# A mixture-of-experts layer behind attention: the experts' weights spread over partitions by DMAs instead of matmuls

## The edit

Each group's transposed weights (8 x 512) are written to DRAM and read back, one row broadcast to 128 partitions, into two buffers `wb`, two rows by SyncE's queue and six by ScalarE's. The matmuls with `pick`, ScalarE's copies and the high and low parts of the weights go. In every second pair of sequences the two sequences stand swapped on the partitions of `x_in` and in the columns of the placed queries, so that neighbouring pieces of a query row join to longer runs; x and the output move in four DMAs for each group. From the third group on the value projection is issued in two parts in neighbouring slots. The order of the work ahead of the first step differs, and more filler transposes stand there.

```diff
-    x_v = x.rearrange("(g r b) s d -> g (b s) r d", r=PAIRS, b=2)
+    x_v = x.rearrange("(g n q) s d -> g s q n d", n=PAIRS // 2, q=4)
-    o_v = out.rearrange("(g r b) s d -> g (b s) r d", r=PAIRS, b=2)
+    o_v = out.rearrange("(g n q) s d -> g s q n d", n=PAIRS // 2, q=4)
+    Q_SPREAD = 16 * 4 * 2
+    QUARTERS = [(half, odd_pair, 2 * odd_pair + (half + odd_pair) % 2) for half in range(2) for odd_pair in range(2)]
+    ROWS_MOVED = 16 * len(QUARTERS)
-    AHEAD = [..., (1, NORM1), (1, XN1), (0, V_OUT), (0, V_MOVE), (1, TURN_C), (1, K_OUT), (1, TURN_X), (1, Q_OUT)]
+    AHEAD = [..., (0, V_OUT), (1, NORM1), (0, V_MOVE), (1, TURN_C), (1, XN1), (1, K_OUT), (1, TURN_X), (1, Q_OUT)]
-        pick = sb("pick", [P, E, P], F32R)
-        w_round = sb("w_round", [P, PAIRS, E], F32R)
-        w_split = sb("w_split", [P, PAIRS, 2, E])
-        wT = sb("wT", [P, TOK], F32R)
-        wb = sb("wb", [P, TOK])
+        wT = sb("wT", [E, TOK])
+        w_dram = nc.dram_tensor("w_dram", [2, E, TOK], F32).ap()
+        wb = sb("wb", [P, 2, TOK])
...
# queries: one set of DMAs for q_hi, one for q_lo
-                    spread(sp, 0, q_rows_of, q_placed)
+                    spread_q(sp, 0, q_placed)
                     if begun(g, 2):
-                        spread(sp, 1, q_rows_of, q_placed)
+                        sp.wait_ge(q_lo_ready, g + 1)
+                        spread_q(sp, 1, q_placed)
+        def spread_q(eng, half, placed):
+            for part in (2 * half, 2 * half + 1):
+                for b in range(2):
+                    row = S * PARTS * DH * b + S * DH * part
+                    to = f32(q_rows[row:row + S * DH].rearrange("p j r m -> p j (r m)"))
+                    src = f32((q_hi, q_lo)[half][:, b, :, :].rearrange("p r k -> p (r k)"))
+                    if b:
+                        eng.dma_start(to.rearrange("p j (n m) -> p j n m", n=2)[:, :, :, SEQ:3 * SEQ], src).then_inc(placed, 16)
+                    else:
+                        for at, r, n in ((0, 0, 1), (7, 1, 1), (3, 2, 2)):
+                            eng.dma_start(to[:, :, SEQ * at:SEQ * (at + n)], src[:, SEQ * r:SEQ * (r + n)]).then_inc(placed, 16)
+        def of_quarter(rows, half, odd_pair):
+            return rows[SEQ * half:SEQ * (half + 1)].rearrange("p (n r) d -> p r n d", r=2)[:, odd_pair]
...
# loads of x and stores of out: four DMAs each
-                sp.dma_start(x_in[:, odd], x_v[g]).then_inc(x_loaded, 16)
+                for half, odd_pair, q in QUARTERS:
+                    sp.dma_start(of_quarter(x_in[:, odd], half, odd_pair), x_v[g][:, q]).then_inc(x_loaded, 16)
-                sp.dma_start(o_v[g], o_sb[:]).then_inc(stored, 16)
+                for half, odd_pair, q in QUARTERS:
+                    sp.dma_start(o_v[g][:, q], of_quarter(o_sb[:], half, odd_pair)).then_inc(stored, 16)
...
# the weights' broadcast: SyncE
+            def experts(g, odd, slot):
+                if slot == W_TURN + 2:
+                    sp.wait_ge(wT_ready, g + 1)
+                    sp.dma_start(w_dram[odd], wT[:]).then_inc(w_stored, 16)
+                    sp.wait_ge(w_stored, 16 * (g + 1))
+                    spread_weight(g, odd, 0)      # waits for prod_ready, E * g + e - 1, if begun(g)
+                    spread_weight(g, odd, 1)
# ScalarE
-            def spread_weight(g, e):
-                act.wait_ge(wb_made, E * g + e + 1)
-                if e or begun(g):
-                    act.wait_ge(prod_ready, E * g + e)
-                nc.scalar.copy(wb[:], p_y[:, (e + 1) % 2, :]).then_inc(wb_ready, 1)
+            def spread_weight(g, odd, e):
+                act.wait_ge(prod_ready, E * g + e - 1)
+                act.dma_start(wb[:, e % 2, :], w_dram[odd, e:e + 1, :].broadcast_to([P, TOK])).then_inc(wb_loaded[e % 2], 16)
             def experts(g, odd, slot):
-                if slot % CH == 2:
-                    if slot > CH:
-                        spread_weight(g, slot // CH - 1)
-                    elif begun(g):
-                        spread_weight(g - 1, E - 1)
+                if slot % CH == 3 and slot // CH >= 2:
+                    spread_weight(g, odd, slot // CH)
# VectorE: the product of expert e, from slot 4 (e + 1) + 3 to slot 4 (e + 2) + 1 (expert 1: 12)
-                dve.wait_ge(wb_ready, E * g + e + 1)
+                dve.wait_ge(wb_loaded[e % 2], 16 * (E // 2 * g + e // 2 + 1))
-                nc.vector.tensor_tensor(prod[:, e % 2, :], p_y[:, e % 2, :], wb[:], ALU.mult).then_inc(prod_ready, 1)
+                nc.vector.tensor_tensor(prod[:, e % 2, :], p_y[:, e % 2, :], wb[:, e % 2, :], ALU.mult).then_inc(prod_ready, 1)
-                    nc.vector.tensor_copy(w_round[:], w_norm[:]).then_inc(round_done, 1)
-                    nc.vector.tensor_copy(w_split[:, :, 0, :], f32(w_round[:]))
-                    nc.vector.tensor_tensor(w_split[:, :, 1, :], w_norm[:], f32(w_round[:]), ALU.subtract).then_inc(weights_ready, 1)
# GpSimd: the adds of acc two slots later each; the memset and two selects of `pick` are gone
# VectorE: q_hi written by three tensor_scalar (one before), q_lo by three (two before)
# TensorE
-                nc.tensor.matmul(p_y[:, (e + 1) % 2, :], pick[:, e, :], wT[:], start=True, stop=True).then_inc(wb_made, 1)
-                if c == 0 and (e or begun(g)):
-                    pe.wait_ge(wb_ready, E * g + e)
+                if c == 0 and (e >= 2 or begun(g)):
+                    pe.wait_ge(prod_ready, E * g + e - 1)
-            keep_busy(9)
+            keep_busy(13)
...
+                if begun(g, 2) and slot == V_OUT - 1:
+                    project_values(g, 0, PAIRS // 2)
                 if slot == V_OUT:
+                    project_values(g, PAIRS // 2 if begun(g, 2) else 0, PAIRS).then_inc(v_made, 1)
# and, in the first groups alone: keep_busy of 3, 8, 4 and 12 more transposes at four places
```

More of the change, by code:

```diff
@@ L237, in build @@
         wT_turned = sem("wT_turned")
-        round_done = sem("round_done")
         compared = sem("compared")
         wT_ready = sem("wT_ready")
-        wb_made = sem("wb_made")
-        wb_ready = sem("wb_ready")
+        w_stored = sem("w_stored")
+        wb_loaded = [sem(f"wb_loaded_{k}") for k in (0, 1)]
         up_done = sem("up_done")
@@ L322, in x_bank @@
         def x_bank(g):
-            return p_t[:] if begun(g) else p_y[:, 0, :]
+            return p_t[:] if begun(g, 2) else p_y[:, g, :]
         def o_bank(g, r):
@@ L333, in spread @@
                 for part in range(PARTS):
-                    row = 2 * PARTS * DH * s + PARTS * DH * b + DH * part
+                    row = S * PARTS * DH * b + S * DH * part + DH * s
                     to, src = rows_of(s, b, part, slice(row, row + DH))
@@ L338, in q_moves, with q_parts @@
         def q_moves(n):
-            return (S * n - min(n, 2)) * SPREAD
+            return (S * n - min(n, 2)) * Q_SPREAD
+        def spread_q(eng, half, placed):
[9 more added lines that the diff above has]
+                            eng.dma_start(to[:, :, SEQ * at:SEQ * (at + n)], src[:, SEQ * r:SEQ * (r + n)]).then_inc(placed, 16)
+        def q_parts(to, blocks, quarters):
+            return ((to[:, 0, 0:2, :], blocks[:, 0:8:7, :]), (to[:, 0, 2:4, :], blocks[:, 3:5, :]),
+                    (to[:, 1].rearrange("p (n r) k -> p n (r k)", r=2), quarters[:, :, SEQ:3 * SEQ]))
+        def of_quarter(rows, half, odd_pair):
+            return rows[SEQ * half:SEQ * (half + 1)].rearrange("p (n r) d -> p r n d", r=2)[:, odd_pair]
         def k_rows_of(s, b, part, rows):
             return k_rows[rows, :, s, :, :], (k_hi, k_lo)[part % 2]
-        def q_rows_of(s, b, part, rows):
-            return q_rows[rows, :, :, SEQ * b:SEQ * b + SEQ], (q_hi, q_lo)[part // 2]
         def begun(g, n=1):
@@ L429, in store @@
                 sp.wait_ge(out_ready, g + 1)
-                sp.dma_start(o_v[g], o_sb[:]).then_inc(stored, 16)
-            def experts(g, odd, slot):
+                for half, odd_pair, q in QUARTERS:
+                    sp.dma_start(o_v[g][:, q], of_quarter(o_sb[:], half, odd_pair)).then_inc(stored, 16)
+            def spread_weight(g, odd, e):
+                if begun(g):
+                    sp.wait_ge(prod_ready, E * g + e - 1)
+                sp.dma_start(wb[:, e % 2, :], w_dram[odd, e:e + 1, :].broadcast_to([P, TOK])).then_inc(wb_loaded[e % 2], 16)
+            def experts(g, odd, slot):
+                if slot == W_TURN + 2:
[4 more added lines that the diff above has]
+                    spread_weight(g, odd, 1)
                 if slot == OUT + 1 and begun(g):
@@ L517, in experts @@
             def experts(g, odd, slot):
-                if slot in (0, CH) and begun(g):
+                if slot in (2, CH + 2) and begun(g):
                     add(g - 1, E - 2 + slot // CH)
-                if slot % CH == 0 and slot // CH >= 3:
+                if slot % CH == 2 and slot // CH >= 3:
                     add(g, slot // CH - 2)
@@ L623, in drain @@
             def drain(g):
```

(70 more changed lines are left out.)

76 lines of the change are left out of this document (24 added, 52 removed).

## What the kernel has to compute

```python
x = x + A(layernorm(x), ctx)          # x, ctx: (128, 64, 128), float32
x = x + F(layernorm(x))
# A: qp, kp, vp = relu(. @ Wq.T), relu(. @ Wk.T), relu(. @ Wv.T), in 16 heads of 8
#    out = softmax(qp kp^T / sqrt(8)) vp, for each of the 128 sequences of 64 tokens and each head
# F: w = softmax(x @ router_w); the 4 largest of 8 are kept and divided by their sum
#    h_e = gelu_tanh(x @ up_w[e])       # 128 -> 512, 8 experts
#    out = sum over the kept e of w_e * (h_e @ down_w[e])
```

## Baseline

| | before |
|---|---|
| median of 3 runs, us | 1163.15 |
| profiled execution, us | 1155.69 |
| span of its profile, us | 1154.0 |
| TensorE matmul busy | 1110.8 us (96%) |
| VectorE busy | 958.2 us (83%) |
| ScalarE busy | 687.8 us (60%) |
| GpSimd busy | 691.4 us (60%) |
| mean granted clock of TensorE | 0.983 |
| DMA packets, bytes | 131199, 55.96 MB |
| queue filled by SyncE, share of 16 DMA engines | 38.4% |

### Its profile

The page is one execution under the profiler, slowest core; times in us unless marked ns, Lnnn a source line. Parts: engine busy times, 40 slices in busy tenths (PEclk is TensorE's granted clock), DMA queues, the critical chain, the costliest instruction groups (busy, mean ns, idle before and its releaser), DMA issues.

```text
span 1154.0 us, 18847 instructions
## 1 busy us (share of the span) xinstructions
PE 1110.8 (96%) x6076; PEld 928.2 (80%) x6076; DVE 958.2 (83%) x1939; ACT 687.8 (60%) x1111; POOL 691.4 (60%) x561
## 2 busy tenths in 40 slices
PE   4689999999999999999999999999999999999998
PEld 3678888887888888888887888888788888878876
DVE  6578898888889888888988889788888988887777
ACT  2246566566655666565566656566665665666665
POOL 6145574856558475664847656474755748466673
PEclk8689999999999999999999999999999999999999
DMA  8762434536242452614335362442635243250000
GB/s 159 123 91 38 42 35 52 48 46 64 34 53 31 55 52 46 65 25 51 37 55 56 47 52 32 52 42 50 61 42 49 34 55 44 47 46 10 1 10 10
DMA packets 131199, 55.96 MB, mean 48 GB/s; under 512 B 84384, under 2 KB 129824, under 8 KB 131104
## 3 DMA queue, kind: packets, MB, share of 16 engines
q1 hardware_dynamic: 129760, 53.18, 38.4%
q0 software_dynamic: 768, 1.07, 0.9%
q10 hardware_dynamic: 576, 0.52, 0.4%
HBM read 12.78 MB, written 4.19 MB: 15 GB/s over the span
## 4 chain that ended last, share of the span: by engine, by line
PE 87%; ACT 4%; DVE 3%; SPq 2%; issue 2%; DMA 1%; POOL 1%; DVEq 0%; POOLq 0%
PE p_u L932 10%; PE p_y L932 10%; PE p_u L934 10%; PE p_u L933 10%; PE p_y L934 9%; PE p_y L933 9%; PE p_m L1057 9%; PE p_s L1036 5%; PE p_s L1020 5%; PE p_y L1106 2%; SPq L336 2%; PE p_t L938 2%; ACT L571 2%; ACT probs L571 1%; PE p_t L934 1%
## 5 line engine op out<-in xcount | busy, mean ns | idle before, releaser
L525 POOL TENSOR_TENSOR h_lo<-h_full,h_hi 128x512 fp32r<-128x512 f32 x256 | 342.2, 1345 | 260.9 <-DVE h_hi L894 250.7
L616 ACT ACTIVATE h_full<-p_u 128x512 f32<-128x512 f32 x512 | 306.8, 599 | 314.5 <-PE p_u L934 303.6
L897 DVE TENSOR_TENSOR h_lo<-h_full,h_hi 128x512 fp32r<-128x512 f32 x256 | 225.0, 884 | 47.7 <-ACT h_hi L621 44.2
L932 PE MATMUL p_u<-x_hi,up_hi 128*128 128x512 f32 x512 | 215.9, 422 | 0.0
L932 PE MATMUL p_y<-h_hi,dn_hi 128*128 128x512 f32 x512 | 205.5, 401 | 1.8 <-POOL h_lo L525 0.6
L934 PE MATMUL p_u<-x_hi,up_lo 128*128 128x512 f32 x512 | 202.3, 395 | 0.0
L934 PE MATMUL p_y<-h_hi,dn_lo 128*128 128x512 f32 x512 | 201.8, 394 | 0.0
L933 PE MATMUL p_u<-x_lo,up_hi 128*128 128x512 f32 x512 | 201.6, 394 | 0.0
L933 PE MATMUL p_y<-h_lo,dn_hi 128*128 128x512 f32 x512 | 201.0, 393 | 0.0
L894 DVE CAST h_hi<-h_full 128x512 fp32r<-128x512 f32 x272 | 159.9, 588 | 22.2 <-ACT h_full L616 18.8
L621 ACT ACTIVATE h_hi<-p_u 128x512 fp32r<-128x512 f32 x240 | 143.0, 596 | 0.0
(11 more groups left out here) (151 smaller groups left out, 1621.0 us busy)
## 6 DMA issues: line engine op xcount, KB each, us to landing
k_rows<-k_hi SPq DMA_DIRECT2D x124, 64.0 KB
k_rows<-k_lo SPq DMA_DIRECT2D x124, 64.0 KB
q_rows<-q_hi SPq DMA_DIRECT2D x120, 64.0 KB
q_rows<-q_lo SPq DMA_DIRECT2D x120, 64.0 KB
x_in<-in_x_dram SPq DMA_DIRECT2D x16, 256.0 KB, 9.1
c_in<-in_ctx_dram SPq DMA_DIRECT2D x16, 256.0 KB, 8.8
v_rows<-v_sb SPq DMA_DIRECT2D x64, 64.0 KB, 5.5
out_dram<-c_in SPq DMA_DIRECT2D x16, 256.0 KB, 6.5
```

The source lines that it names most:

```text
L525: nc.gpsimd.tensor_tensor(h_lo[:, slot % NH, :], h_full[:, slot % NH, :], f32(h_hi[:, slot % NH, :]), ALU.subtract).then_inc(h_lo_pool, 1)
L616: nc.scalar.activation(h_full[:, slot % NH, :], p_u[:, slot % 2, :], ACT.Gelu_apprx_tanh).then_inc(h_full_ready, 1)
L897: nc.vector.tensor_tensor(h_lo[:, slot % NH, :], h_full[:, slot % NH, :], f32(h_hi[:, slot % NH, :]), ALU.subtract).then_inc(h_lo_dve, 1)
L932: nc.tensor.matmul(out, lhs_hi, rhs_hi, start=start, stop=False)
```

## Forecast, written ahead of the run

The prediction took TensorE to bound the kernel wherever the experts run. It summed 1163 - 29 (picks) - 4 (start) + 3 (end) = 1133 us, put at 1131 because the profiled execution was below the median; range 1115 to 1145.

## On the chip

The edit hardly moved the run time (-0.43%).

| | before | after |
|---|---|---|
| median, us (20 runs of each) | 1155.27 | 1150.81 |
| lowest and highest, us | 1148.95, 1163.88 | 1144.95, 1155.5 |
| profiled execution, us | 1155.69 | 1152.61 |
| span of its profile, us | 1154.0 | 1150.9 |

The ratio is 0.9957 with a 95% interval of 0.9936 to 0.9977: faster by 0.4%, not by the 2.8% that was forecast. The first three runs of before had a median of 1163.15; over twenty it is 1155.27. The two profiles differ in their mean granted clock, 0.983 before and 0.974 after; from 120 to 1080 us it was 1.00 in both.

What follows compares the result with a forecast made beforehand.

Steps and rivals of the forecast that it cites:

- TensorE bounds the kernel; what leaves its list leaves the end: Where the experts run: TensorE, busy 63.93 of 64 us, is the bound, so work removed from it shortens the kernel.
- A pick takes 0.23 us: In each of 16 groups: 8 picking matmuls of 0.23 us TensorE time go, 128 x 0.23 = 29 us saved.
- The broadcast's landing is hidden and its traffic is harmless: From the third expert on: some 12 us cover loads of 6.2 and 9.1 us; DMA share 0.40 bears 2 MB more a group.
- 4 us saved at the start: At the start: of TensorE's single 11.0 us wait for VectorE's split of the router, 4 us are saved.
- 3 us lost at the end, by the last load: At the very end: nothing covers the last broadcast load, which adds 3 us.
- The base: Whole kernel: the time before the change, taken as 1163 us, from which the forecast's terms were counted.
- The rival named: Late broadcasts delay VectorE's products, TensorE waits some 3 us a group, kernel takes 1180 us; slower by over 1%: chance 0.05.

## Afterwards

### Why the forecast of 1131 us was wrong

The main cause of the outcome is that TensorE was the bound by a hair only: the period of a group fell by 0.64 us where 1.84 us of matmuls (8 of 0.23 us) were taken out, and the rest was lost, in good part to waits for VectorE, GpSimd and ScalarE. Two kernels split this. The first took the picking matmuls out of the old kernel and kept all else, ScalarE's copies too, which read a constant. The period fell by 0.82 us (68.06 to 67.24) and the time to 1143.3 us, in four runs; 1.0 of the 1.84 us was lost even in the old order of work, and TensorE's waits for VectorE and ScalarE from 120 to 1080 us grew by just that, from 5.7 to 19.1 us or 0.96 us a group. The second put the changed kernel's products and adds back in their old slots, of the 32 that a group passes. The period fell by 1.5 us in half of the groups (to 66.5) and by 1.1 in the median, and the whole time to 1144.5 us in four runs (1139.3 to 1147.0), against 1150.8 us for the change as made (1145.0 to 1155.5).

So, beside that, the change's own new order of products and adds cost up to 0.9 us a group, in the form of new waits for GpSimd: TensorE waited 0.86 us a group for low parts of GpSimd, and not at all for them with the old slots. In the mean of the profile the old slots gave only 0.25 us a group, because in six groups a subtraction of VectorE and an add of GpSimd started within 0.01 us of each other, the add was served first and the subtraction took 1.82 us instead of 0.69. TensorE's named waits grew by 0.5 us a group through the change; the remaining 0.7 of the 1.2 us lost is not put down to an engine by the profile's list of waits.

Point by point:

- **"TensorE bounds the kernel; what leaves its list leaves the end." This step failed.** It was read from a stretch with TensorE busy for 63.93 of 64 us and VectorE for 54.48, as if VectorE had 9.5 us to spare wherever TensorE gives time back. A group is no even mixture. Summed over the old kernel's timelines for four groups, VectorE is busy for 97% or more of 14 of the 32 slots, 10 to 13 and 21 to 23 among them, and ScalarE for 99% of slots 13 and 14; VectorE's spare time lies elsewhere, such as a third of slot 14 and six tenths of slot 25. A warning stood in the waits of before: TensorE already waited 0.4 us a group for ScalarE's exponentials, and with the picks gone this wait grew by the time of the pick ahead of it. In place of the step the runs showed 0.82 us a group for 1.84 in the old order of work and 0.64 in the new one.
- **"A pick takes 0.23 us."** Right in size: in the runs without picks, seven of the eight slots of a group that had one became 0.23 us shorter. The eighth became a wait for the exponentials at once, another 0.26 us were lost at slot 22, to a wait for a low part of VectorE, and 0.56 us at the transposes of the routing weights in slot 2, which came to wait for VectorE's rounding of the weights. The sum 128 x 0.23 was no saving but an upper bound.
- **"The broadcast's landing is hidden and its traffic is harmless."** Right. With the broadcasts cut to 16 of 512 columns the kernel took 1150.0 us at a period of 67.41 us, where it has 1150.8 and 67.42 with all 512. The broadcasts landed in 3.1 us on SyncE's queue and 3.9 us on ScalarE's.
- **"4 us saved at the start."** Not shown. The first group's weights were transposed 3.2 us later in the profile of after. But other profiles of kernels with the old order of work ahead of the first step had 90.0, 87.4 and 88.2 us beside its 83.8, and those with the changed order 84.1 to 87.0 us. At a granted clock of 0.90 or more from 56 to 72 us both gave 84 us; at 0.50 the changed one gave 86.3 to 87.0 us and the old one 87.4 to 90.0.
- **"3 us lost at the end, by the last load."** The end lost 2.4 us and not by a load: no product there waited for one. 1.7 us of it lie behind the start of the last addition. There the output is stored by four DMAs, whose issues take SyncE 2.55 us, instead of by one of 0.37 us; this is read from the two traces, no run tested it. The other 0.7 us stand between the transposes of the last group's weights and that addition. So the size came near by luck.
- **The base.** 1163.15 us was the median of three runs that differ by 11 us; over twenty it is 1155.3 us. It entered the forecast as its base; 32 us of gain were forecast, 4.5 measured.
- **The rival named**, that late broadcasts make products wait, didn't come: the idle time ahead of all 128 products is 1.5 us in the changed kernel. What wasn't asked was whether moving the products and adds costs anything. It got no term, and with the old slots the kernel was 6.3 us faster.

On collisions: a cast of VectorE from SBUF to SBUF takes 0.42 us alone, but 112 of the 158 that start while GpSimd runs an elementwise operation in the changed kernel end 0.3 to 0.4 us after it. About as many casts were slow as before, but they were held longer (mean of all 678 ns against 588). The Trainium skill, in "SBUF — State Buffer", section "SBUF: two separate sides", calls the port pair that the two engines share an exclusive lock, held for a whole instruction, with the other engine fully blocked. These traces agree, with 1.00 us for a cast that began 0.57 us into a 1.28 us add. Short casts are no measure of the time by themselves: putting the products alone back made the casts short (549 ns) and the kernel slower, 1171.1 us, as products then waited 49 us for adds.

### What to carry to other kernels

A busy share of 99% says that an engine is the bound, not by how much. Before counting matmuls as saved, take them out alone (or make them tiny) and look at the period of the loop; it takes one run, and here it would have shown 0.8 us of the 1.8. When work is moved to make room for a new path, move it in a run of its own: here the old places with the new path were 6 us better than the new places, while moving the products back without the adds, or shifting one product and one add, didn't help. And look at single periods and not only at their median: which of two operations started first, by 0.05 us or less, went with periods of 66.5 us or of 67.3 us and more in one profile.

### What the runs showed of the hardware

Two casts of VectorE and an add of GpSimd, by the timelines of the changed kernel:

```profile
501.63 1.00 DVE L908 CAST h_hi<-h_full 128x512 fp32r<-128x512 f32 x1
...
540.14 0.42 DVE L908 CAST h_hi<-h_full 128x512 fp32r<-128x512 f32 x1
```

```profile
501.06 1.28 POOL L537 TENSOR_TENSOR acc<-acc,prod 128x512 f32<-128x512 f32 x1
```

The first cast ends 0.29 us after the add; the second meets no operation of GpSimd and takes 0.42 us. A subtraction with two inputs in SBUF behaves alike: 0.69 us alone, 1.66 when it met an add, ending 0.54 us after it. Which of two operations is held goes by the order of their starts. With the old slots in the changed kernel, VectorE's subtraction took 0.69 us and GpSimd's add 1.8 where the subtraction began 0.01 to 0.05 us ahead; where the add began with it or 0.01 us ahead, they took 1.82 and 1.28. The products, which read one input from PSUM, took 0.67 to 0.69 us in every profile, whatever GpSimd did.

A row of 512 weights read from DRAM to 128 partitions (256 KB) landed in 3.1 us (SyncE's queue) and 3.9 us (ScalarE's) in the median beside the other traffic, and 34 MB more in all left VectorE's product and ScalarE's gelu at their means of 0.68 and 0.60 us.

The granted clock is not the same in each run of one program. Of the twenty runs of the changed kernel the ten with a mean clock of 0.979 or less took 1151.0 to 1155.5 us, the ten with 0.982 or more 1145.0 to 1150.6 us. In its profile the clock was 1.00 from 120 to 1080 us and 0.50 from 56 to 72 us; the kernel before had 0.90 from 56 to 72 us.
